# A four-layer graph kernel: first attention scores ahead of the last gathers, and the last layer in column halves

## The chip, the cores and the metric

The kernel runs on the 8 cores of one Trainium2 chip. Each core computes one batch element of eight; there is no traffic between cores. The metric is device microseconds of the slowest core, from a run of the whole program. The time of a kernel is the median of its runs.

## The reference

The input x is 8 x 1024 nodes x 64 features, with one 1024 x 1024 0/1 adjacency matrix `adj` with a full diagonal (its rows grow sparser with the node number). Four layers, each with a layer norm and a relu before it and a residual around it:

```python
h = relu(layernorm(x)); x = x + L0(h, H, adj)     # hyperedge attention
h = relu(layernorm(x)); x = x + L1(h, adj)        # three steps of neighbour sums and small products
h = relu(layernorm(x)); x = x + L2(h, adj)        # graph attention
h = relu(layernorm(x)); x = x + L3(h, adj)        # graph convolution

def gat_layer(x, graph, W, b):                    # L2: 8 heads of width 128, leaky relu, then one more layer to 64
    h = x @ W
    s = einsum('bnd,bmd->bnm', h, h) * graph
    s = where(s == 0.0, -1e16, s)
    return einsum('bnm,bmd->bnd', softmax(s, 2), h) + b

# L3
A_td = A + eye(n); dinv = rsqrt(sum(A_td, 1))
H = einsum('bmd,nm->bnd', X, dinv[:, None] * A_td * dinv[None, :])
X_p = einsum('bnd,kd->bnk', H, W)
```

## The kernel before

Names: P = 128 partitions, T = 8 tiles of 128 nodes, TT = 4, HALF = 512, F = 64. PSUM is eight banks of 512 fp32 columns. Feature-major tensors hold two node halves on 64 + 64 partitions; `half(par)` picks one of the two. The kernel is written by hand: each engine has its own instruction list, in the order of the code, and semaphores (`wait_ge`) tie them. Nothing reorders; what stands behind a waiting instruction waits too. TensorE multiplies, transposes and fills gaps with `unread(n, b)`: n matmuls of `ones` with `ones` that nobody reads (line 184, two records each). ScalarE and VectorE move results out of PSUM. GpSimd has no work in the stretches that change; the queue of SyncE issues the loads and the store.

**Third layer, first attention.** Rows of the adjacency matrix have few entries, so each group of 16 nodes attends over at most 128 gathered neighbours (COLS), in 32 blocks (BLOCKS). The gathers run as matmuls with one-hot selections, in 4 octets (OCTS) of 8 blocks; each octet has 4 sets, so there are 16 units u. `gathered(u)` (line 1397) is 12 matmuls into bank u % 6; ScalarE copies even units out (line 1535, semaphore xc_s), VectorE odd ones (line 1620, xc_v). `neighbours_turned(v)` (line 1409), 4 transposes, two for each octet and always an octet late, goes into bank 6 or 7 and is copied by ScalarE (even v, lines 1539, 1542) or VectorE (odd v, 1624, 1649). Then come 8 steps of 4 blocks. For step s: `scores(s)` on TensorE (16 matmuls of line 1427, 8 of line 1433, banks 0, 1 or 2, 3), `top(s, par)` on VectorE (negated maximum, line 1628), `weights(s, par)` on ScalarE (four exps with accumulated sums, line 1549), `normalised(s, par)` on VectorE (reciprocal 1634, scaling 1636), `weights_turned(s, par)` (four transposes, line 1444, bank 4 or 5, copied out by ScalarE, line 1558), `values(s)` (line 1457) and `sums_out(s)` on VectorE. Before the change no step starts until all octets are gathered: TensorE's order is the 16 units, scores(0), the last two turns, scores(1), filler, weights_turned(0, 0), filler, weights_turned(0, 1), and so on.

**Third layer, output attention.** After features, projection and `scores(t)` (line 1772), 8 tiles t each have a masked maximum on VectorE (1933), an exp over 1024 columns on ScalarE (1876), eight transposes `turned(t)` (1781) into banks 4 and 5, copied half by ScalarE (1881) and half by VectorE (1942), and `values(tt, js)` (1792), which needs both tiles of a pair. `sums_back` (1799) turns the sums, `attended` on VectorE (1958, 1960) applies them.

**Fourth layer.** In two halves i of four tiles: `statistics(i)` (VectorE, 1965 to 1972), `rooted(i)` (ScalarE, 1900), `normalised(i)` (VectorE, 1977 to 1984), `rows_turned(i)` (TensorE, 188), `rows_ready(i)` (ScalarE, 1906), `projected(i)` (TensorE, 1836, then the row scaling by `dinv` into `z3` on VectorE, 1992). Then `product(qs)` (line 283): for each tile q two matmuls of 512 columns, one for each partition half, into bank 3. VectorE scales the product by `dinvT` (2028), TensorE turns it back (200), VectorE adds `own3` (2037; own3 is made in 2014 and 2017), and SyncE stores the whole output (1732). Between, VectorE reduces safety tests (2021 to 2025), TensorE sums them over partitions (1857) and VectorE writes one integer flag (2030 to 2034). At the end each engine loads the flag (`value_load`, line 1720) and branches over a long general version of the third layer, which these inputs never need; TensorE, SyncE and ScalarE load it where their lists end, VectorE after its last sum. The branch, a drain and a barrier of all engines (line 2212) close the program.

## Time and profile before

| | |
|---|---|
| time, median of 3 runs | 240.5 us (240.29 to 242.3) |
| profiled execution | 241.16 us; span of its slowest core (core 6) 239.5 us |
| spans of the 8 cores | 236.6 to 239.5 us |
| busy | TensorE 91%, weight loads 65%, VectorE 70%, ScalarE 48%, GpSimd 14% |
| last adjacency reload before the fourth layer | 4 transfers issued from 175.1 to 176.4, waited for 13.9 us |
| store of the output, 256 KB | 3.1 us from issue to landing |

A span runs from the first to the last instruction of a core; the profiled execution takes 1.66 us more than the span of its slowest core. Busy TensorE does not mean useful TensorE: fillers count. Times in rows are microseconds from the span's start. An engine's row gives its start, its length from the first start to the last end in the row, line, operation, operands, count, and in brackets how long the engine stood idle before it and what released it. Neighbouring instructions overlap by about 0.1 us at their ends, so the pitch of a series is shorter than the length of one.

### The profile page before, as it was taken

To read this page: it belongs to the slowest core of one execution; us is meant where nothing else is said; L and a number is where in the kernel's file an instruction comes from. 1 tells how busy PE (TensorE), PEld (TensorE's weight loads), DVE (VectorE), ACT (ScalarE), POOL (GpSimd) and SP (SyncE) were. 2 spreads that over 40 slices of the span, in tenths; PEclk is the share of its full clock that TensorE was granted. 3 is DMA by queue.
4 is the path that set the end of the run, shared out by engine and by line. 5 is a ranking of instruction groups with operands and counts; after the bars stand their busy time and mean duration, and the time that the engine had idled before them with its cause. 6 is when DMAs were issued, how large, how long until landed. Compare 5 with 4: busy or idle time off the path is not lost.

```text
span 239.5 us, 6816 instructions; the slowest of 8 cores (236.6 to 239.5 us)
## 1 busy us (share of the span) xinstructions
PE 218.2 (91%) x2510; PEld 155.7 (65%) x2511; DVE 167.9 (70%) x429; ACT 115.5 (48%) x309; POOL 33.4 (14%) x64
## 2 busy tenths in 40 slices
PE   7969999999986999999989999999899987999981
PEld 7755644677876666668588877777565534688530
DVE  1775758879754798868986576888876678746532
ACT  2431172245242953413635479999966446554100
POOL 5320315866507000000000000000000000000000
PEclk9988769999999999999999999999999999999999
DMA  6999200000000792000000000000039700000001
GB/s 133 294 334 338 107 4 3 5 0 3 3 1 0 131 172 52 0 3 1 4 3 3 3 0 3 3 3 0 3 126 276 302 1 3 0 3 0 0 4 53
DMA packets 2054, 14.24 MB, mean 59 GB/s; under 512 B 224, under 2 KB 224, under 8 KB 736
## 3 DMA queue, kind: packets, MB, share of 16 engines
q1 hardware_dynamic: 1872, 11.64, 15.1%
q0 software_dynamic: 144, 2.10, 4.9%
q8 instruction: 23, 0.38, 0.7%
q14 instruction: 15, 0.12, 0.2%
HBM read 15.57 MB, written 0.26 MB: 66 GB/s over the span
## 4 chain that ended last, share of the span: by engine, by line
PE 53%; DVE 7%; issue 5%; ACT 2%; DVEq 0%; ACTq 0%
PE ps L1103 9%; PE ps L1397 4%; PE ps L1744 3%; PE ps L1792 3%; PE ps L1444 3%; PE ps L283 3%; PE ps L1300 3%; PE ps L1457 3%; PE ps L1427 3%; PE ps L1781 3%; DVE picks L1933 2%; PE ps L1772 2%; PE ps L1078 2%; PE ps L1364 2%; PE ps L1348 2%
## 5 line engine op out<-in xcount | busy, mean ns | idle before, releaser
L184 PE MATMUL ps<-ones 128*128 128x128 f32 x146 | 23.2, 310 | 2.3 <-POOL ones L454 1.5
L184 PEld LDWEIGHTS ps<-ones 128*128 128x128 f32 x146 | 21.0, 222 | 3.8 <-issue 3.7
L1549 ACT ACTIVATE adjM<-ps,nmax 128x128 f32<-128x128 f32 x64 | 22.6, 377 | 0.0
L1103 PE MATMUL ps<-adjT,hn 128*64 128x256 f32 x192 | 21.8, 382 | 0.0
L1103 PEld LDWEIGHTS ps<-adjT,hn 128*64 128x64 f32 x192 | 13.3, 137 | 7.4 <-issue 1.0
L490 POOL TENSOR_TENSOR dd<-dd,beta 128x640 f32<-128x640 f32 x8 | 10.9, 1372 | 23.4 <-DVE beta L941 14.6
L1549 ACT ACTIVATION_READ_ACCUMULATOR adjM<-ps,nmax 128x1 f32 x64 | 14.0, 218 | 0.0
L1318 DVE SCALAR_TENSOR_TENSOR picks<-picks 128x512 f32<-128x512 f32 x16 | 10.3, 687 | 3.9 <-PE ps L1744 2.8
L1444 PE MATMUL ps<-ident,adjM 128*128 128x128 f32 x64 | 10.0, 280 | 3.0 <-DVE adjM L1636 3.0
L1310 ACT ACTIVATE picks<-ps,w_s 128x512 f32<-128x512 f32 x16 | 10.1, 685 | 5.4 <-PE ps L1300 4.3
L1636 DVE TENSOR_TENSOR adjM<-adjM,rz 128x512 f32<-128x512 f32 x16 | 11.1, 693 | 1.7
L1628 DVE TENSOR_REDUCE nmax<-ps 128x4 f32<-128x512 f32 x16 | 10.9, 687 | 1.8 <-PE ps L1433 1.8
L497 POOL TENSOR_TENSOR ee<-ee,wgt 128x640 f32<-128x640 f32 x8 | 11.1, 1398 | 4.4 <-DVE ee L935 3.7
L1876 ACT ACTIVATE picks<-picks,ntop 128x1024 f32<-128x1024 f32 x8 | 9.2, 1146 | 4.5 <-DVE ntop L1937 4.4
L1397 PE MATMUL ps<-picks,p 128*64 128x248 bf16 (+1 forms) x192 | 11.0, 273 | 0.0
L1558 ACT ACTIVATE adjM<-ps 128x512 f32<-128x512 f32 x16 | 9.6, 600 | 2.3 <-PE ps L1444 2.3
L1933 DVE CUSTOM_DVE_ANT_0 picks<-ps,adj 128x1024 f32<-128x1024 f32 x8 | 9.8, 1225 | 1.2 <-DVE tick L1931 0.5
L1781 PE MATMUL ps<-ident,picks 128*128 128x128 f32 x64 | 8.6, 278 | 2.2 <-DVE picks L1942 1.3
L1397 PEld LDWEIGHTS ps<-picks,p 128*64 128x64 bf16 x192 | 10.2, 110 | 0.4 <-issue 0.3
L1444 PEld LDWEIGHTS ps<-ident,adjM 128*128 128x128 f32 x64 | 6.7, 140 | 5.7 <-issue 5.3
L599 PEld LDWEIGHTS ps<-G,sel 64*128 64x128 bf16 x240 | 7.5, 94 | 4.4 <-issue 4.2
L1781 PEld LDWEIGHTS ps<-ident,picks 128*128 128x128 f32 x64 | 6.8, 141 | 5.4 <-issue 5.2
(331 smaller groups left out, 483.7 us busy)
## 6 DMA issues: line engine op xcount, KB each, us to landing
adjT<-adj_t SPq DMA_DIRECT2D x8, 1024.0 KB, 13.6
adj<-adj_n POOLq DMA_DIRECT2D x1, 2048.0 KB, 15.7
w_s<-w SPq DMA_DIRECT2D x1, 1701.0 KB, 21.8
w_s<-w SPq DMA_DIRECT2D x1, 704.5 KB, 7.6
w_s<-w SPq DMA_DIRECT2D x1, 257.0 KB, 3.8
xs<-x SPq DMA_DIRECT2D x1, 256.0 KB, 3.7
out<-adj SPq DMA_DIRECT2D x1, 256.0 KB, 3.1
```

Source lines behind the costliest of these rows:

```text
L184: nc.tensor.matmul(bank[b][:, 0:P], ones[:, :], ones[:, :], start=True, stop=True)
L490: nc.gpsimd.tensor_tensor(dd[:, t % RING, :, :], dd[:, t % RING, :, :], beta[:, t, :].unsqueeze(2).to_broadcast([P, SLOTS, F]), ALU.mult)\
L497: nc.gpsimd.tensor_tensor(ee[:, t, :, :], ee[:, t, :, :], wgt[:, t, :].unsqueeze(2).to_broadcast([P, SLOTS, F]), ALU.mult)\
L1103: mm = nc.tensor.matmul(hid_in[a][half(par), :], hn[:, q, :], adjT[:, q, at:at + HALF // 2], start=False, stop=q == T - 1, skip_group_chec ...
L1318: nc.vector.scalar_tensor_tensor(leaky[:, i % 4, :], cat[:, i % 3, :], 0.01, cat[:, i % 3, :], ALU.mult, ALU.max).then_inc(h_["leaky"], 1)
L1397: mm = nc.tensor.matmul(bank[u % 6][half(par), 0:8 * cap], part[:, q, :], Sel[:, g0, 0:cap, :], start=q == q0 and j == 0, stop=q == q1 - 1 ...
L1444: mm = nc.tensor.transpose(bank[4 + par][:, i * P:(i + 1) * P], Pb[:, s % 2, par, i, :], ident[:, :])
L1549: nc.scalar.activation(Pb[:, s % 2, par, i, :], bank[2 * (s % 2) + par][:, i * COLS:(i + 1) * COLS], ACT.Exp, bias=top_g[:, s, par, i:i + ...
L1628: nc.vector.tensor_reduce(top_g[:, s, par, :], bank[2 * (s % 2) + par].rearrange("p (b c) -> p b c", b=WIDE), X, ALU.max, negate=True).the ...
L1636: nc.vector.tensor_tensor(Pb[:, s % 2, par, :, :], Pb[:, s % 2, par, :, :], rz[:, s, par, :].unsqueeze(2).to_broadcast([P, WIDE, COLS]), A ...
L1781: mm = nc.tensor.transpose(bank[4 + j // 4][:, j % 4 * P:(j % 4 + 1) * P], Po[:, t % 2, j * P:(j + 1) * P], ident[:, :])
L1933: nc.vector.tensor_tensor_reduce(U[:, t % 2, :], ps[:, b:b + 2, :].rearrange("p a n -> p (a n)"), adj16[:, t, :], 1.0, -3.0e38, ALU.mult, ...
```

## The change

**Early scores.** scores(0) moves ahead of the gathers of the last octet, which now use banks 2 to 5; it waits for the first two octets only. ScalarE's `weights(0, 0)` and `weights(0, 1)` go ahead of its copies of units 12 and 14; VectorE's `top(0, ·)` and `normalised(0, ·)` go between its copies. scores(1) goes ahead of the last two neighbour turns, weights_turned(0, 1) ahead of scores(2), and the fillers unread(3, 5) and unread(4, 4) are gone.

**Output attention.** values(2, first) moves from t = 6 to 7, values(2, second) behind turned(7), where unread(4, 3) stood; ScalarE's sums_out(0) moves from t = 7 to 6; the unread(2, 3) behind sums_back(1) is gone.

**Fourth layer.** The row scaling of the first four tiles moves from VectorE (one instruction) to ScalarE (four, each of 64 columns, with semaphore z3_s). The adjacency product, the scaling, the turn back, the sum and the store are each split into two halves of 256 columns (128 KB in the store); the product's second half uses bank 6. The test product stands between the halves. VectorE loads the flag ahead of the sums. The general version only has its counts changed (those hunks are left out, as are the bodies of functions that only move).

```diff
@@ -1260,6 +1260,11 @@
         TURN_BANKS = (3, 2)
         WIDE = 4
         STEPS = BLOCKS // WIDE
+        LAST_OCT = len(SETS) * (OCTS - 1)
+
+        def gather_bank(u):
+
+            return u % 6 if u < LAST_OCT else 2 + u - LAST_OCT
         Pb, PT = (adjM[:, 4 * i:4 * i + 4, :].rearrange("p q n -> p (q n)").bitcast(fp32)
                   .rearrange("p (d a b c) -> p d a b c", d=2, a=2, b=WIDE) for i in range(2))
         sums, rz = (sb(n, [P, STEPS, 2, WIDE], scope=l2) for n in ("sums", "rz"))
@@ -1388,13 +1393,14 @@
                     elif u == 5:
                         eng.wait_ge(v_["dinv_s"], 1)
                     elif u >= 6:
-                        eng.wait_ge(q_["xc_s"] if u % 2 == 0 else q_["xc_v"], (u - 6) // 2 + 1)
+                        before = u - 6 if u < LAST_OCT else u - 4
+                        eng.wait_ge(q_["xc_s"] if u % 2 == 0 else q_["xc_v"], before // 2 + 1)
                     (q0, q1), cap = SETS[s], CAPS[s]
                     for q in range(q0, q1):
                         for j, part in enumerate((p1, p2, p3)):
                             for par in range(2):
                                 g0 = (q * 2 + par) * OCTS + o
-                                mm = nc.tensor.matmul(bank[u % 6][half(par), 0:8 * cap], part[:, q, :], Sel[:, g0, 0:cap, :],
+                                mm = nc.tensor.matmul(bank[gather_bank(u)][half(par), 0:8 * cap], part[:, q, :], Sel[:, g0, 0:cap, :],
                                                       start=q == q0 and j == 0, stop=q == q1 - 1 and j == 2)
                     mm.then_inc(q_["gathered"], 1)
 
@@ -1408,18 +1414,15 @@
                     for i in range(WIDE):
                         mm = nc.tensor.transpose(bank[6 + v % 2][:, i * P:(i + 1) * P], Xc[:, v * WIDE + i, :], ident[:, :])
                     mm.then_inc(q_["vt"], 1)
-                for o in range(OCTS):
-                    for s in range(len(SETS)):
-                        gathered(len(SETS) * o + s)
-                    if o >= 1:
-                        for i in range(2):
-                            neighbours_turned(2 * (o - 1) + i)
 
                 def scores(s):
                     if s == 0:
                         eng.wait_ge(v_["rep"], T)
-                        eng.wait_ge(q_["xc_s"], len(SETS) // 2 * OCTS - 1)
-                        eng.wait_ge(q_["xc_v"], len(SETS) // 2 * OCTS - 1)
+                        eng.wait_ge(q_["xc_s"], 4)
+                        eng.wait_ge(q_["xc_v"], 4)
+                    if s == 1:
+                        eng.wait_ge(q_["xc_s"], LAST_OCT // 2 + 1)
+                        eng.wait_ge(q_["xc_v"], LAST_OCT // 2 + 1)
                     if s >= 2:
                         eng.wait_ge(q_["weights"], 2 * WIDE * (s - 1))
                     for i in range(WIDE):
@@ -1459,19 +1462,23 @@
                                                   start=True, stop=True)
                     mm.then_inc(q_["values"], 1)
 
-                scores(0)
+                for o in range(OCTS):
+                    if o == OCTS - 1:
+                        scores(0)
+                    for s in range(len(SETS)):
+                        gathered(len(SETS) * o + s)
+                    if o >= 1:
+                        for i in range(2):
+                            neighbours_turned(2 * (o - 1) + i)
+                scores(1)
                 for i in range(2):
                     neighbours_turned(2 * (OCTS - 1) + i)
                 for s in range(STEPS + 1):
-                    if s == 1:
-                        unread(3, 5)
                     if s >= 1:
                         weights_turned(s - 1, 1)
-                    if s + 1 < STEPS:
+                    if s >= 1 and s + 1 < STEPS:
                         scores(s + 1)
-                    if s == 0:
-                        unread(4, 4)
-                    elif s == STEPS - 1:
+                    if s == STEPS - 1:
                         eng.wait_ge(q_["weights"], 2 * WIDE * s)
                         eng.wait_ge(q_["ot_v"], STEPS // 2)
                         features(0)
@@ -1528,8 +1535,29 @@
...
                 for o in range(OCTS):
-                    for u in range(len(SETS) * o, len(SETS) * (o + 1), 2):
+                    for i in range(2):
+                        u = len(SETS) * o + 2 * i
+                        if o == OCTS - 1:
+                            weights(0, i)
                         eng.wait_ge(q_["gathered"], u + 1)
                         dst, src = gathered_to(u)
                         nc.scalar.activation(dst, src, ACT.Copy).then_inc(q_["xc_s"], 1)
...
-                for s in range(STEPS + 1):
+                for s in range(1, STEPS + 1):
                     if s < STEPS:
                         weights(s, 0)
-                    if 1 <= s <= STEPS:
-                        weights_turned(s - 1, 1)
+                    if s == 1:
+                        weights_turned(0, 0)
+                    weights_turned(s - 1, 1)
                     if s < STEPS:
                         weights(s, 1)
                         weights_turned(s, 0)
...
-                for par in range(2):
-                    top(0, par)
+                for o in range(OCTS):
+                    if o == 1:
+                        checked()
+                    if o == OCTS - 1:
+                        for par in range(2):
+                            top(0, par)
+                    for i in range(2):
+                        u = len(SETS) * o + 2 * i + 1
+                        eng.wait_ge(q_["gathered"], u + 1)
+                        dst, src = gathered_to(u)
+                        nc.vector.tensor_copy(dst, src).then_inc(q_["xc_v"], 1)
+                        if o == OCTS - 1 and i == 0:
+                            normalised(0, 0)
+                    if o >= 1:
+                        eng.wait_ge(q_["vt"], 2 * o)
+                        dst, src = turned_to(2 * o - 1)
+                        nc.vector.tensor_copy(dst, src).then_inc(q_["vt_v"], 1)
+                normalised(0, 1)
+                top(1, 0)
                 eng.wait_ge(q_["vt"], 2 * OCTS)
                 dst, src = turned_to(2 * OCTS - 1)
                 nc.vector.tensor_copy(dst, src).then_inc(q_["vt_v"], 1)
-                for s in range(STEPS + 2):
+                top(1, 1)
+                for s in range(1, STEPS + 2):
@@ -1728,10 +1746,11 @@
                 eng.wait_ge(h_["adj"], 16 * (T // CHUNK))
-                eng.wait_ge(c_["sum"], 1)
-                eng.dma_start(out, res[:, :, :]).then_inc(c_["stored"], 16)
+                for a in range(2):
+                    eng.wait_ge(c_["sum"], a + 1)
+                    eng.dma_start(out[:, half_tiles(a), :], res[:, half_tiles(a), :]).then_inc(c_["stored"], 16)
                 need["sync"] = flag(eng)
-                eng.wait_ge(c_["stored"], 16)
+                eng.wait_ge(c_["stored"], 32)
@@ -1813,16 +1832,14 @@
                         values(1, first)
                     elif t == 6:
                         values(1, second).then_inc(h_["values"], 1)
+                    elif t == 7:
                         values(2, first)
-                    elif t == 7:
-                        values(2, second)
                         sums_back(0)
                     turned(t)
-                unread(4, 3)
+                values(2, second)
                 values(3, range(T)).then_inc(h_["values"], 1)
                 unread(2, 3)
                 sums_back(1)
-                unread(2, 3)
@@ -1837,27 +1854,43 @@
-                def product(qs):
+                def product(qs, a):
                     for q in qs:
-                        mm = adjacency_product(bank[3], z3, q)
+                        for par in range(2):
+                            at = par * HALF + a * HALF // 2
+                            mm = nc.tensor.matmul(bank[(3, 6)[a]][half(par), half_columns(a)], z3[:, q, :],
+                                                  adjT[:, q, at:at + HALF // 2], start=q == 0, stop=q == T - 1)
                     return mm
+
+                def products(qs):
+                    for a in range(2):
+                        product(qs, a)
+
+                def last_back(a):
+                    eng.wait_ge(c_["scaled"], a + 1)
+                    for tt in (2 * a, 2 * a + 1):
+                        mm = nc.tensor.transpose(bank[(4, 2)[a]][:, columns_of(tt)], o3[:, columns_of(tt)], ident[:, :])
+                    mm.then_inc(c_["back"], 1)
                 rows_turned(0)
                 unread(2, 3)
                 projected(0)
                 unread(3, 3)
                 eng.wait_ge(h_["adj"], 16 * (T // CHUNK))
+                eng.wait_ge(c_["z3_s"], TT)
+                products(range(0, 2))
+                rows_turned(1)
+                products(range(2, 3))
+                projected(1)
+                products(range(3, 4))
                 eng.wait_ge(c_["z3"], 1)
-                product(range(0, 3))
-                rows_turned(1)
-                product(range(3, 4))
-                projected(1)
-                eng.wait_ge(c_["z3"], 2)
-                product(range(4, T)).then_inc(c_["product"], 1)
+                product(range(4, T), 0).then_inc(c_["product"], 1)
                 eng.wait_ge(h_["worst"], 1)
                 nc.tensor.matmul(bank[0][0:1, 0:5], ones[:, 0:1], bad[:, :], start=True, stop=True)\
                     .then_inc(h_["bad"], 1)
-                eng.wait_ge(c_["scaled"], 1)
-                transpose_back(bank[4], o3).then_inc(c_["back"], 1)
+                product(range(4, 6), 1)
+                last_back(0)
+                product(range(6, T), 1).then_inc(c_["product"], 1)
+                last_back(1)
                 need["tensor"] = flag(eng)
 
@@ -1890,8 +1923,9 @@
                     if t + 1 < T:
                         weights(t + 1)
                     else:
+                        nc.scalar.preload_act_table(ACT.Sqrt)
+                    if t == T - 2:
                         sums_out(0)
-                        nc.scalar.preload_act_table(ACT.Sqrt)
                     turned(t)
@@ -1904,9 +1938,18 @@
...
+                def scaled_rows(i):
+                    if i == 0:
+                        eng.wait_ge(v_["dinv"], 1)
+                    eng.wait_ge(c_["z"], i + 1)
+                    for t in range(i * TT, (i + 1) * TT):
+                        nc.scalar.activation(z3[:, t, :], bank[(2, 7)[i]][:, t * F:(t + 1) * F], ACT.Copy,
+                                             scale=dinv[:, t:t + 1]).then_inc(c_["z3_s"], 1)
                 rooted(0)
                 sums_out(1)
                 rows_ready(0)
+                scaled_rows(0)
                 rooted(1)
                 rows_ready(1)
                 need["scalar"] = flag(eng)
...
@@ -2006,11 +2048,11 @@
                 statistics(0)
                 normalised(0)
                 attended(1)
-                projected(0)
                 statistics(1)
                 normalised(1)
                 projected(1)
-                eng.wait_ge(c_["z3"], 2)
+                eng.wait_ge(c_["z3"], 1)
+                eng.wait_ge(c_["z3_s"], TT)
                 nc.vector.tensor_tensor(own3[:, :, :], z3[:, :, :], per_feature(dinv), ALU.mult)\
                     .then_inc(c_["own_term"], 1)
...
-                eng.wait_ge(c_["product"], 1)
+
+                def last_scaled(a):
+                    eng.wait_ge(c_["product"], a + 1)
+                    cols = half_columns(a)
+                    nc.vector.tensor_tensor(o3[:, cols], bank[(3, 6)[a]][:, cols], dinvT[:, cols], ALU.mult)\
+                        .then_inc(c_["scaled"], 1)
+
+                def last_sum(a):
+                    eng.wait_ge(c_["back"], a + 1)
+                    cols = half_columns(a)
+                    nc.vector.tensor_tensor(late[4][:, cols], late[3][:, cols], bank[(4, 2)[a]][:, cols], ALU.add)\
+                        .then_inc(c_["sum"], 1)
                 eng.wait_ge(v_["dinv_s"], 1)
-                nc.vector.tensor_tensor(o3[:, :], bank[3], dinvT[:, :], ALU.mult).then_inc(c_["scaled"], 1)
+                last_scaled(0)
                 eng.wait_ge(h_["bad"], 1)
                 st.did(nc.vector.tensor_reduce(badrow[:, :], bank[0][0:1, 0:5], X, ALU.max))
                 st.wait()
                 st.did(nc.vector.tensor_scalar(badrow[:, :], badrow[:, :], 1.0, None, ALU.min))
                 st.wait()
                 nc.vector.tensor_copy(flags[0:1, 1:2], badrow[:, :]).then_inc(h_["flags"], 1)
+                need["vector"] = flag(eng)
                 eng.wait_ge(c_["base"], 1)
-                eng.wait_ge(c_["back"], 1)
-                nc.vector.tensor_tensor(late[4], late[3], bank[4], ALU.add).then_inc(c_["sum"], 1)
-                eng.wait_ge(c_["sum"], 1)
-                need["vector"] = flag(eng)
+                last_sum(0)
+                last_scaled(1)
+                last_sum(1)
```

## Rows read from the trace of the kernel before

**Rows 1.** Busy us by stretch: PE, PEld, DVE, ACT, POOL; then granted clock, DMA.
```profile
150.00:160.00 10.00, 9.29 (x118) 7.41 (x117) 8.94 (x18) 9.33 (x44) 0.00 (x0) 1.00 0.01 3
193.00:200.00 7.00, 4.74 (x30) 2.59 (x28) 5.87 (x15) 4.21 (x7) 0.00 (x0) 1.00 0.00 1
```
**Rows 2.** TensorE in order of time, last gathers to steady attention.
```profile
132.38 2.81 PE L1397 MATMUL ps<-picks,p 128*64 128x248 bf16 x48
...
136.15 1.16 PE L1427 MATMUL ps<-adjT,Y 64*128 64x128 f32 x16
...
137.71 1.04 PE L1409 MATMUL ps<-ident,adjT 128*128 128x128 f32 x8
...
140.25 1.11 PE L184 MATMUL ps<-ones 128*128 128x128 f32 x8
...
147.56 0.63 PE L1444 MATMUL ps<-ident,adjM 128*128 128x128 f32 x4 [0.23 <-DVE adjM L1636]
...
151.62 0.63 PE L1444 MATMUL ps<-ident,adjM 128*128 128x128 f32 x4 [0.23 <-DVE adjM L1636]
```
**Rows 3.** ScalarE in order of time, and a piece of the chain of waits.
```profile
138.41 0.60 ACT L1542 ACTIVATE adjT<-ps 128x512 f32<-128x512 f32 x1 [1.94 <-PE ps L1409]
...
142.85 1.51 ACT adjM L1549 x8
```
**Rows 4.** VectorE in order of time, first attention step.
```profile
137.75 1.29 DVE L1628 TENSOR_REDUCE nmax<-ps 128x4 f32<-128x512 f32 x2 [0.74 <-PE ps L1433]
...
140.79 0.69 DVE L1636 TENSOR_TENSOR adjM<-adjM,rz 128x512 f32<-128x512 f32 x1
```
**Rows 5.** TensorE in order of time, from output attention to the end.
```profile
211.53 2.22 PE L1792 MATMUL ps<-picks,Y 128*64 128x128 f32 x32
...
218.35 1.97 PE L1792 MATMUL ps<-picks,Y 128*64 128x128 f32 x32 [0.16 <-issue]
...
222.64 0.68 PE L1836 MATMUL ps<-w_s,adj 128*128 128x128 f32 x4 [0.18 <-ACT adj L1906]
...
229.54 3.65 PE L283 MATMUL ps<-adjT,adj 128*64 128x512 f32 x16 [0.68 <-DVE adj L1992]
...
234.20 0.63 PE L200 MATMUL ps<-ident,adj 128*128 128x128 f32 x4 [0.89 <-DVE adj L2028]
```
**Rows 6.** VectorE in order of time, fourth layer.
```profile
220.47 0.43 DVE L1984 SCALAR_TENSOR_TENSOR adj<-adj,ln_std 128x256 f32<-128x256 f32 x1 [0.17 <-DVE ln_std L1981]
...
223.44 0.42 DVE L1992 TENSOR_TENSOR adj<-ps,dinv 128x256 f32<-128x256 f32 x1 [1.02 <-PE ps L1836]
...
226.23 0.43 DVE L1984 SCALAR_TENSOR_TENSOR adj<-adj,ln_std 128x256 f32<-128x256 f32 x1 [0.17 <-DVE ln_std L1981]
...
228.97 0.42 DVE L1992 TENSOR_TENSOR adj<-ps,dinv 128x256 f32<-128x256 f32 x1 [2.31 <-PE ps L1836]
...
231.42 0.15 DVE L2025 TENSOR_SCALAR bad<-bad 128x1 f32<-128x1 f32 x1
...
233.37 0.69 DVE L2028 TENSOR_TENSOR adj<-ps,dinvT 128x512 f32<-128x512 f32 x1 [1.79 <-PE ps L283]
...
234.94 0.69 DVE L2037 TENSOR_TENSOR adj<-adj,ps 128x512 f32<-128x512 f32 x1 [0.33 <-PE ps L200]
```
**Rows 7.** A ScalarE group (busy, mean ns) and a stretch of 256-column products.
```profile
L765 ACT ACTIVATE sc<-sc,nmx 128x64 f32<-128x64 f32 x8 | 2.7, 333 | 0.0
...
80.03 7.13 PE L1103 MATMUL ps<-adjT,hn 128*64 128x256 f32 x64
```
**Rows 8.** The end: store, flag load, drains (ns min/median/max, first and last start).
```profile
235.70 0.35 SPq L1732 DMA_DIRECT2D out<-adj  x1
...
L1720 DVEq TENSOR_LOAD <-flags x1: 326/326/326, 235.8 to 235.8; - x1
...
L2212 PEldq DRAIN  x1: 73/73/73, 238.8 to 238.8; - x1
L2212 DVEq DRAIN  x1: 42/42/42, 239.3 to 239.3; - x1
```

46 lines of the change are left out of this document (17 added, 29 removed).

## The prediction

> **What bounds the kernel now.** I read the chain of waits first; it runs mostly through TensorE, with short pieces of the other engines between. Then the busy times by stretch: in steady attention TensorE is busy 9.3 of 10 us and ScalarE 9.3 too, at the full granted clock (1.00, the 2.4 GHz level) [rows 1]. So a gain has to come from places where the chain leaves TensorE or TensorE runs filler. There are two near the change. At the start of the third layer's attention the last gathers run from 132.38, scores of step 0 from 136.15 to 137.7, and then TensorE fills with matmuls on `ones` (8 records at 140.25, 6 more at 142) while ScalarE makes the first weights [rows 2]. And from 211 to the end the work is one narrow chain through TensorE, ScalarE and VectorE [rows 5, 6].
>
> All times below are in the profiled execution (span 239.5, time 241.16). Its time lies 0.66 above the median of the three runs, 240.5; the sum is made on it and the same difference is then taken from the median.
>
> **Early scores.** Work is moved, not added: scores(0), 16 + 8 records in 1.56 us (136.15 to 137.71), goes ahead of the last octet's four gathers; banks 2 to 5 replace 0 to 3 for those gathers so that scores can hold 0 and 1. The gathers wait for evacuations of units 8 to 11, long done. Seven filler matmuls go. Scheduling it out from the rows, each term with its row:
> - TensorE: scores(0) 132.4 to 133.95; four gathers (2.74 us) to 136.7; turns 4 and 5 (1.02) to 137.7; scores(1) to 139.25; turns 6 and 7 to 140.3 [rows 2].
> - VectorE's first maximum starts 1.60 after the scores do (137.75 against 136.15) [rows 2, 4], so 134.0 to 134.65.
> - ScalarE, now the queue that decides: four exps with their reads take 1.51 to the end, of which about 0.1 overlaps the next instruction; a 512 or 248 column evacuation takes 0.60, pitch 0.5 [rows 3]. So weights(0,0) 134.75 to 136.15, evacuation 136.65, weights(0,1) 138.05, two evacuations 139.05, wait for turn 6 to 139.9, its copy 140.4, weights(1,0) 141.8, the two turned copies 142.8, weights(1,1) ending 144.3.
> - VectorE normalises in 1.0 (reciprocal, pitch 0.28, then the 0.69 scaling) [rows 4], TensorE follows 0.25 later: the fourth turn of weights starts at 145.6.
>
> Before it starts at 147.56, and from there the loop repeats in 4.06 to 4.1 us (147.56, 151.62) [rows 2]. The loop's own order is untouched, so the lead of **1.95** stays, through the adjacency reload (issued at the last values, landed 14 us later, over 30 us before its use). Behind the exps on ScalarE now wait the evacuations of units 12 and 14: TensorE needs 12 at 137.7 (scores(1)) and 14 at 139.25 (turn 6), and both are in by 136.65 and 138.55. Bounds: if the chain slipped by one evacuation at each of two places, 1.95 less 1.0; if ScalarE had no wait for turn 6 (0.85), 2.3. I take 1.95, the schedule's own value.
>
> **Last attention tiles.** values(2, first) moves from step 6 to 7 and values(2, second) behind turned(7), so the turn of tile 6 no longer stands behind 1.02 us of products, and the copy of sums(0) is earlier on ScalarE. Path: five blocks of 1.02 (half of the 32 records at 211.53), one pair of transposes 0.34, and values(3) 1.97 give 219.0; before it is 218.35 + 1.97 = 220.3 [rows 5]. VectorE's copy of turned(7) follows TensorE's end at 216.0 and is done when values(2, second) is (217.0): no wait. Gain 1.3. From here to the projection is 2.3 us before (220.3 to 222.64) [rows 5]; two fillers go (4 records, pitch 0.11 [rows 2]), 0.4 less: projected(0) at 220.9, done 221.6. VectorE's normalised(0), 220.47 + 0.43 before [rows 6], comes 1.2 sooner, 219.7, and its reader starts at 219.9: still covered.
>
> **Row scaling on ScalarE.** One 0.42 us VectorE instruction becomes four 128x64 activations with a column scale. This form has no row. From below, the 4-column activations at about 0.3; from above, 0.38 of the 128x128 exp; nearest is the 64-column exp, 333 ns [rows 7]. Four pipelined at 0.24 pitch: 1.05 (0.95 to 1.25), 0.65 worse on the way to TensorE: first product 222.9. But VectorE stood idle 1.02 before its version [rows 6] and need not now: statistics(1) starts at 221.1 instead of 223.8, and normalised(1) ends at 223.95 instead of 226.66. TensorE multiplies two tiles (4 x 0.44, the pitch of 256-column products [rows 7]) till 224.65 and finds it ready. With VectorE's version the first product would start 0.6 earlier and then wait for normalised(1) until 225.1, 0.45 later than this. So here the slower engine wins by 0.45. The Trainium skill, "ScalarE: Activation LUTs", Rules for kernel authors, says to put a multiply on VectorE; its What ACT_TABLE_LOAD costs section prices such an activation at 280 ns + 0.833 ns a column, 333 ns at 64 columns, with which the 64-column row agrees. By the rule the edit alone is a loss of 0.6 and the total would be 3.7 instead of 4.3; the idle before the VectorE row is why I don't follow it. The square-root table costs nothing more: copies already run between the roots without a load; if one were needed each way, 1.28 each.
>
> **Products in halves.** 512 columns become 2 x 256: 0.88 a tile against 0.91 in the final stretch (3.65 for 4 tiles) [rows 5, 7]: no cost. Then: rows_turned(1) to 225.0, tile 2 225.9, projected(1) 226.5, tile 3 227.35, tiles 4 to 7 of half 0 229.1. VectorE's safety test ends 2.6 after projected's scaling starts (228.97 to 231.57) [rows 6], now 226.7 + 2.6 = 229.3, so the small test product waits 0.35: a new wait, since before it had 1.5 us to spare. Tiles 4, 5 of half 1 to 230.4, transposes 230.8, tiles 6, 7 to 231.65. VectorE scales half 0 meanwhile (0.42), makes the flag, loads it (326 ns) [rows 8] and adds half 0 until 231.7; scaled(1) 231.95 to 232.4, transposes 232.9, last sum ends at **233.45**. Before: 234.94 + 0.69 = 235.63 [rows 6]. Only half of scaling, transposing and adding stays behind the last product.
>
> **The end.** Before, VectorE loads the flag after the sum (235.8) and drains at 239.3; TensorE, done at 234.8, drains at 238.8, and the store lands 3.1 after 235.70 [rows 8]. The branch over the unused part costs each engine 3 to 4 us wherever the load is. After: VectorE 233.45 + 3.3 = 236.7; TensorE 232.9 + 4.0 = 236.9; the store 233.5 + 3.1 + 0.2 = 236.8. Half a store isn't in the trace; between 0 and 3.1, I take 3.1, as it can't win past TensorE's drain anyway. End 237.1 with the closing barrier, **2.4** less. The first half's store is issued 1.7 us earlier and out of the way.
>
> **Sum.** 1.95 + 2.4 = 4.35: 236.8 against 241.16, **236.2** against the median.
>
> **Rivals.**
> - *The last layer turns into waits.* The test product stands between the halves, so every delay of VectorE now holds TensorE; ScalarE's four copies stand before the second root. If a table load pair (2.6 us) or a slip of that size arises, the last layer gives nothing: 240.5 - 1.95 = 238.5. For: the margins are 0.1 to 0.35 us. Against: the copies between roots now run without a load. Chance 0.09.
> - *ScalarE bounds the early scores*, it being 93% busy in steady state [rows 1], and the lead is lost: 240.5 - 2.4 = 238.1. Against: it idles 1.94 before 138.41 and half of the gather stage [rows 3]. Chance 0.06.
> - *Slower: the clock.* Thirteen fillers go, nine of them in gaps. If the granted clock fell to the 1.2 GHz level at about 219, some 11 us of matmul till 232 would double, 236.2 + 8 to 11, about 245; it decides once more than 4.3 us of matmul run at half. Against: after the change TensorE waits only 0.7 at a time there, and from 193 to 200, with TensorE busy 4.7 of 7 us, the granted clock stayed 1.00 [rows 1]. The Trainium skill, "TensorE: Matmul & The Clock Gate", What's actually happening, says that throttled is the default and activity releases it; by that fillers could matter. Chance 0.04.
> - *It doesn't do what it says* (the order in each queue comes out the same for the path): 240.5. Chance 0.02.
>
> **Numbers.** Forecast 0.79, its own range 235.1 to 237.6 (early scores 1.0 to 2.3, the rest 1.9 to 3.0, runs scattered by 0.3 or so). Leaving out the slower case, no change and half of the others, the range is 235.0 to 238.2. A measurement tells 1% (2.4 us) from no change. Faster (below 238.1): 0.79 + 0.04; within 1%: 0.13; slower 0.04.
>
> **What would show it.** Right: fourth turn of weights at about 145.6 with ScalarE unbroken from 134.7; no filler at 140; values(3) ending 3.3 earlier in absolute time; first product 1.05 behind the ScalarE copies' start; 256-column products at 0.44; last sum at about 231.5. Wrong: a wait of TensorE on the test product above 0.5, a table load among the copies, a first product waiting on something else, a granted clock below 1 after 132, or TensorE's drain more than 4.2 after its last transpose.

## The result and the profile after

The changed kernel takes 237.07 us (median of 4 runs, 236.7 to 237.53) against 240.39 for the kernel before on the same chip; ratio 0.9871, 95% interval 0.9842 to 0.9899, so 2.4 to 3.8 us less, 3.3 by the medians. The forecast was 236.2. The profiled execution took 237.53 us, its slowest core (core 4) 236.0, the eight cores 233.0 to 236.0. The cores of one execution reach the gathers 2 to 5 us apart, in every kernel here. In part this is the granted clock, which before 36 us stood at 0.50 for 10 us on core 4 here (gathers at 122.1) and for 3 us on core 6 (119.2). The change doesn't touch that part. Times below are therefore steps between two marks of one core, and where a table gives them, the median of eight cores.

The page of the kernel after: the line of busy times and the group of the filler (line, engine, operation, operands, count, then busy us and mean ns, idle time before it); below them the filler of the kernel before.

```profile
PE 214.2 (91%) x2516; PEld 154.1 (65%) x2517; DVE 167.4 (71%) x430; ACT 116.3 (49%) x313; POOL 33.8 (14%) x64
...
L184 PE MATMUL ps<-ones 128*128 128x128 f32 x120 | 19.3, 314 | 2.3 <-POOL ones L454 1.6
```
```profile
L184 PE MATMUL ps<-ones 128*128 128x128 f32 x146 | 23.2, 310 | 2.3 <-POOL ones L454 1.5
```

TensorE is busy 91% of the span, as before, and the share doesn't show the gain: 4.0 us of busy time went (218.2 before), 3.9 of them filler, and 3.5 us of span.

**Early scores.** TensorE of the kernel after in order of time, core 4. This core runs 0.18 us earlier than core 6 of the kernel before at this point, by the start of the gathers.

```profile
132.20 1.16 PE L1430 MATMUL ps<-adjT,Y 64*128 64x128 f32 x16
...
133.85 2.81 PE L1403 MATMUL ps<-picks,p 128*64 128x248 bf16 x48
...
140.06 1.04 PE L1447 MATMUL ps<-ident,adjM 128*128 128x128 f32 x8
...
145.58 0.63 PE L1447 MATMUL ps<-ident,adjM 128*128 128x128 f32 x4 [0.72 <-DVE adjM L1636]
```

Scores of step 0 stand ahead of the last 48 gather records, the filler at 140 [rows 2] is gone, and the fourth turn of weights starts at 145.58 where it was 147.56.

**ScalarE there**, same core, in order of time.

```profile
134.59 0.37 ACT L1544 ACTIVATE adjM<-ps,nmax 128x128 f32<-128x128 f32 x1 [2.06 <-DVE nmax L1628]
...
135.98 0.62 ACT L1563 ACTIVATE adjT<-ps 128x248 f32<-128x248 f32 x1
136.37 0.36 ACT L1544 ACTIVATE adjM<-ps,nmax 128x128 f32<-128x128 f32 x1
...
139.88 0.60 ACT L1570 ACTIVATE adjT<-ps 128x512 f32<-128x512 f32 x1 [1.10 <-PE ps L1415]
```

From 134.59 ScalarE has no gap until it waits 1.10 for the turn of neighbours: that is its slack. A copy between exps costs 0.39 (135.98 to 136.37). The lead holds to the last values (50.9 against 52.7 in the table below), so the rival in which ScalarE bounds this stage and the lead is lost is out.

**The end of the third layer and the fourth**, TensorE, core 4 after.

```profile
213.81 3.10 PE L1811 MATMUL ps<-picks,Y 128*64 128x128 f32 x48
...
218.78 0.68 PE L1853 MATMUL ps<-w_s,adj 128*128 128x128 f32 x4 [0.18 <-ACT adj L1940]
219.30 0.83 PE L184 MATMUL ps<-ones 128*128 128x128 f32 x6
220.63 1.95 PE L1861 MATMUL ps<-adjT,adj 128*64 128x256 f32 x16 [0.50 <-ACT adj L1947]
222.51 0.44 PE L188 MATMUL ps<-ident,adj 128*128 128x128 f32 x2
222.88 1.08 PE L1861 MATMUL ps<-adjT,adj 128*64 128x256 f32 x8
...
224.54 2.81 PE L1861 MATMUL ps<-adjT,adj 128*64 128x256 f32 x24
227.89 0.19 PE L1888 MATMUL ps<-bad,ones 128*1 128x5 f32 x2 [0.54 <-DVE bad L2067]
228.01 1.08 PE L1861 MATMUL ps<-adjT,adj 128*64 128x256 f32 x8
229.03 0.44 PE L1872 MATMUL ps<-ident,adj 128*128 128x128 f32 x2
229.40 1.08 PE L1861 MATMUL ps<-adjT,adj 128*64 128x256 f32 x8
231.17 0.41 PE L1872 MATMUL ps<-ident,adj 128*128 128x128 f32 x2 [0.69 <-DVE adj L2072]
```

Three things are to be seen. The products now come in five pieces; from start to start (or end) they take 1.88, 1.02, 2.8, 1.02 and 1.05, together 7.7 us. The test product (L1888) holds TensorE 0.54 us. And of the tail only one small transpose pair waits for VectorE, 0.69.

VectorE of the same stretch:

```profile
224.72 0.42 DVE L2034 TENSOR_TENSOR adj<-ps,dinv 128x256 f32<-128x256 f32 x1 [2.72 <-PE ps L1853]
225.67 0.69 DVE L2056 TENSOR_TENSOR adj<-adj,dinv 128x512 f32<-128x512 f32 x1 [0.53 <-DVE adj L2034]
...
227.59 0.15 DVE L2067 TENSOR_SCALAR bad<-bad 128x1 f32<-128x1 f32 x1
...
231.68 0.42 DVE L2078 TENSOR_TENSOR adj<-adj,ps 128x256 f32<-128x256 f32 x1 [0.66 <-PE ps L1872]
```

The idle of 0.53 ahead of `own3` (L2056) is what makes the safety test (L2067) late for TensorE. The row scaling on ScalarE, and the store in halves with its issues and, from the page, the median of its landing:

```profile
219.56 0.93 ACT L1947 ACTIVATE adj<-ps,dinv 128x64 f32<-128x64 f32 x4 [0.92 <-PE ps L1853]
```

```profile
L1751 SPq DMA_DIRECT2D out<-adj x2: 344/344/344, 230.1 to 232.2; - x2
...
DMA to landing us min/median/max: 1.7/2.4/3.2
```

The first half lands 1.7 us after its issue, the second 3.2 us: 128 KB take no less than the 256 KB of before (3.1). The drains of SyncE and TensorE at the end (ns, then first and last start):

```profile
L2265 SPq DRAIN  x1: 7/7/7, 235.6 to 235.6; - x1
L2265 PEldq DRAIN  x1: 73/73/73, 235.7 to 235.7; - x1
```

SyncE, which waits for the store, and TensorE, which comes out of the branch, end some 0.1 us apart.

The steps of the two kernels and of all experiments, medians over the eight cores of the profiled execution, in us (projected(0) is the first projection of the fourth layer):

| kernel | gathers to last step's values | to end of values(3) | to projected(0) | to last sum | to end of span |
|---|---|---|---|---|---|
| before | 52.7 | 45.34 | 2.32 | 12.98 | 3.89 |
| after | 50.9 | 43.96 | 1.88 | 13.32 | 3.71 |
| e4_after, the same kernel again | 50.9 | 43.96 | 1.88 | 13.32 | 3.55 |
| e1_scores | 50.9 | 45.38 | 2.32 | 12.98 | 4.48 |
| e2_tiles | 52.7 | 43.96 | 1.88 | 12.98 | 3.97 |
| e3_last | 52.7 | 45.34 | 2.32 | 13.32 | 3.77 |
| e7_scale_vector | 50.9 | 43.96 | 1.88 | 13.65 | 3.59 |
| e11_whole | 50.9 | 43.97 | 1.88 | 12.90 | 4.05 |
| e6_one_wait | 50.9 | 43.96 | 1.88 | 12.90 | 3.53 |
| e5_test_early | 50.9 | 43.97 | 1.88 | 12.71 | 3.79 |
| e12_test_first | 50.9 | 43.96 | 1.88 | 12.56 | 3.88 |
| e10_one_store | 50.9 | 43.96 | 1.87 | 13.32 | 3.83 |
| e8_no_branch | 50.9 | 43.96 | 1.88 | 13.32 | 2.10 |
| e9_no_fill | 50.9 | 43.97 | 1.87 | 14.90 | 4.45 |

After against before: -1.8, -1.38, -0.44, **+0.34**, -0.18, together -3.5. The first two are the moved work (in the first with seven fillers gone too) and the third the filler that stood on the path; the rewritten fourth layer is a loss up to the last sum. The middle three columns agree on the eight cores of a kernel to 0.07 us (apart from e9), the first to 0.2, so they tell tenths apart that the times can't. The last column doesn't: it differs by up to 1.6 us between cores, and by 0.16 between two executions of the changed kernel, so the -0.18 is no more than that.

### The profile page after: what moved, and what is told of

The parts are those of the page before. It is cut to its first block, busy times and chain, and to the rows that moved or that the text cites. A ratio compares the mean times of both kernels' runs of the same rounds, so it can differ in the third digit from the quotient of the medians.

```text
span 236.0 us, 6841 instructions; the slowest of 8 cores (233.0 to 236.0 us)
## 1 busy us (share of the span) xinstructions
PE 214.2 (91%) x2516; PEld 154.1 (65%) x2517; DVE 167.4 (71%) x430; ACT 116.3 (49%) x313; POOL 33.8 (14%) x64
## 4 chain that ended last, share of the span: by engine, by line
PE 48%; DVE 9%; issue 6%; ACT 4%; DVEq 0%; ACTq 0%
PE ps L1103 9%; PE ps L1403 5%; PE ps L1763 3%; PE ps L1811 3%; PE ps L1430 3%; PE ps L1305 3%; PE ps L1800 3%; ACT adjM L1544 2%; PE ps L1861 2%; DVE picks L1976 2%; PE ps L1791 2%; PE ps L1447 2%; DVE adjM L1636 2%; PE ps L1078 2%; PE ps L1369 2%
## 5 line engine op out<-in xcount | busy, mean ns | idle before, releaser
L184 PE MATMUL ps<-ones 128*128 128x128 f32 x120 | 19.3, 314 | 2.3 <-POOL ones L454 1.6
L184 PEld LDWEIGHTS ps<-ones 128*128 128x128 f32 x120 | 17.5, 225 | 3.8 <-issue 3.7
L1103 PEld LDWEIGHTS ps<-adjT,hn 128*64 128x64 f32 x192 | 13.3, 137 | 7.4 <-issue 1.0
## 6 DMA issues: line engine op xcount, KB each, us to landing
adj<-adj_n POOLq DMA_DIRECT2D x1, 2048.0 KB, 16.2
```

The costliest lines, as they stand in the source:

```text
L184: nc.tensor.matmul(bank[b][:, 0:P], ones[:, :], ones[:, :], start=True, stop=True)
L1103: mm = nc.tensor.matmul(hid_in[a][half(par), :], hn[:, q, :], adjT[:, q, at:at + HALF // 2], start=False, stop=q == T - 1, skip_group_chec ...
```

## Experiments

The kernel before was run beside each group of experiments and took 240.39 (with the result above), 240.60 (e1 to e4), 240.51 (e5, e7, e8, e11) and 240.55 (e6, e9, e10, e12). The changed kernel was run beside the first two groups alone. The ratios in brackets are against the kernel before; against the changed kernel (0.9842 to 0.9899) only the intervals of e8, e9 and the three parts stand apart, and the rest is read from the steps.

**Which part brings what.** Three kernels carry one part of the change each; e4_after is the changed kernel run beside them.

```diff
 e1_scores: kernel before with the third layer's first attention as in the change
+ scores(0) ahead of octet 3, scores(1) ahead of the last turns, weights(0, .) ahead of units 12 and 14
 e2_tiles: kernel before with the output attention as in the change
- values(2, first) at t == 6, values(2, second) at t == 7
+ values(2, first) at t == 7, values(2, second) after turned(7); sums_out(0) at t == T - 2
- unread(4, 3); the second unread(2, 3)
 e3_last: kernel before with the fourth layer and the store as in the change
+ scaled_rows(0); product(qs, a); last_back(a); last_scaled(a); last_sum(a); flag ahead of last_sum(0)
```

> Only the early scores of the third layer; everything behind them is the kernel before. Theory: the parts add, and the lead seen in the changed kernel at the fourth turn of weights (1.8 us) reaches the end: 240.4 - 1.8 = 238.6, with no step behind it changed in length. Rival: ScalarE is the bound and the lead is eaten again before the last values (the stretch from the fourth turn to the last values grows by as much): 240.4. If the whole gain of the change came from here: 237.1.

> Only the moves in the output attention (products of pair 2 behind the turn of tile 7, the copy of the first sums one step earlier, two filler groups gone). Theory from comparing the two traces: 1.5 us sooner at the end of the last values and 0.35 for the filler, so 240.4 - 1.85 = 238.55. The prediction said 1.3 + 0.4 = 1.7. Rival: the fourth layer is bound by VectorE, so an earlier start is lost there: above 239.8.

> Only the fourth layer's part: row scaling of four tiles on ScalarE, product, scaling, turn back, sum and store in two halves, flag loaded ahead of the sums. Theory from comparing the traces: first projection to last sum took 12.99 us before and takes 13.32 after, so this part gives nothing: 240.4 + 0.3 = 240.7. The prediction's sum had it at 2.4 - 1.7 = 0.7 sooner: 239.7. Rival: it gains when alone and loses only behind the other two parts, which would show as a stretch near 12.3.

> The changed kernel itself beside its three parts. If the parts add, its gain is the sum of the three, about 3.3 us: 237.1. If they overlap (a wait of one hides behind another) the sum of the three is over 4 us while this stays at 3.3.

Beside a kernel before of 240.60: e1_scores 239.95 (0.9976, 0.9955 to 0.9996), e2_tiles 238.84 (0.994, 0.9919 to 0.996), e3_last 240.76 (1.0013, 0.9994 to 1.0032), e4_after 237.29 (0.9876, 0.9856 to 0.9896). So the last layer, new form and all, is worth nothing by itself: it loses 0.34 us up to the last sum, and the 0.1 less behind it is within the spread of that column. e2 holds its 1.8 us in full in the steps (1.38 + 0.44) and in the time (1.8). e1 holds 1.8 in the steps but only 0.65 in the time (0.1 to 1.1). So up to the last sum the parts add, while their times add to 2.3 where the whole gains 3.3. The table says where the rest of e1 is: 4.48 from the last sum to the end instead of 3.89, and 5.0 to 5.2 on four cores. The page of e1_scores, its list of DMA issues (count, KB, median us to landing):

```profile
out<-adj SPq DMA_DIRECT2D x1, 256.0 KB, 4.5
```

The same store as before the change lands after 4.5 to 4.7 us on four cores and after 2.9 to 3.4 on the others. The DMA records tell the two kinds of core apart. The profile lists packets of the kind `instruction` on two queues of their own. Here are those of queue 8 in e1_scores over the 3.3 us from just before the last sum, on core 1 (231.4 to 234.7), a late one, and on core 3 (232.9 to 236.2):

```profile
q8 instruction: 2, 0.03, 7.6%
```
```profile
q8 instruction: 1, 0.02, 1.8%
```

Over all kernels of the table (14 executions, 112 cores) the count goes with the end without an exception. With one such packet of 16 KB from 0.3 us before the last sum to 3 us behind it (94 cores) the end comes 3.3 to 4.2 us after it; with two (10 cores: four of e1, five of e9, one of e11) 4.4 to 5.2; with none (the eight of e8, without the branch) 2.1 to 2.2. That is a count of what goes together, and no run changes the packets alone. But the price of the end is not a constant that a change upstream leaves alone.

**Is it the branch that ends the kernel?** e8_no_branch leaves out the general version of the third layer, the flag loads and the branch, for every engine.

```diff
- need["tensor"] = flag(eng)      (and of SyncE, ScalarE, VectorE)
- the general version that the branch jumps over
```

> The changed kernel with the general version of the third layer, the flag loads and the branches left out (these inputs never take it). In the changed kernel a core ends 3.6 to 3.9 us after its last sum: the second half's store lands 2.8 to 3.2 us after its issue, though the first half, the same 128 KB, lands in 1.7 to 2.1; TensorE drains 4.3 after its flag load. Theory: the fetch of the instructions behind the branch, on the same 16 DMA engines, delays the store's completion; without it the second half lands in about 1.8 too and the end comes about 2.1 after the last sum: 237.2 - 1.6 = 235.6. Rival: the second half is slow for another reason (its own write, or all cores storing at once): it still lands in about 3, TensorE's drain drops out, and the end is 3.3 after the last sum: 236.8.

235.46 us (0.9788, 0.9759 to 0.9817), 1.6 less than the changed kernel; the end comes 2.10 after the last sum, the 2.1 of the theory and not the 3.3 of the rival. The same line's store and SyncE's drain in this kernel:

```profile
L1751 SPq DMA_DIRECT2D out<-adj x2: 343/344/344, 229.5 to 231.7; - x2
...
DMA to landing us min/median/max: 1.8/1.8/1.8
```

```profile
L2092 PEldq DRAIN  x1: 440/440/440, 230.7 to 230.7; - x1
...
L2092 SPq DRAIN  x1: 7/7/7, 233.5 to 233.5; - x1
```

TensorE drains at once instead of 4.1 us after its last transpose, and both halves land in 1.8 us. So the unused code costs twice: each engine's way over it, and, for the store that is in flight meanwhile, 1.4 us more until it counts as landed. The Trainium skill, "Advanced Engine Details and Errata", Control Flow Timing, puts a compare-and-branch at about 108 ns; the rows here show 4.1 us on TensorE from its last transpose to its drain, the flag load (0.3 us) and one branch across the whole unused version included, and the measurement decides. That the fetch of the instructions beyond the branch takes the time and delays the store fits these rows. It also fits the packets of the kind `instruction`: on core 4 of the changed kernel four start between the last sum and TensorE's drain, 40 KB in all, and in e8 none does. But no run separates fetching from the jump itself, or from the flag load.

**Do the halves pay?** e11_whole keeps the change but for the halves: 512-column products in one bank, one scaling, one set of transposes, one sum, one store.

```diff
- for a in range(2): product(qs, a)
+ for q in qs: mm = adjacency_product(bank[3], z3, q)
- last_back(0); product(range(6, T), 1); last_back(1)
+ transpose_back(bank[4], o3)
```

> The changed kernel with product, scaling, turn back, sum and store whole again; row scaling stays on ScalarE, the flag load stays ahead of the sum, early scores and output attention stay. The stretch from first projection to last sum was 12.98 before and is 13.32. The prediction gave the halves about 0.9 (half of the scaling, turning and adding of 0.69, 0.63 and 0.69). If the halves gain and the ScalarE scaling loses, this stretch is longer than 13.32 (13.9 or so). If the halves cost (product blocks broken up, test product between them), it is shorter: about 12.7, and the time 237.2 - 0.5 = 236.7.

236.93 us (0.9856, 0.9815 to 0.9896), 12.90 against 13.32 to the last sum. TensorE's last stretch:

```profile
223.91 4.51 PE L283 MATMUL ps<-adjT,adj 128*64 128x512 f32 x20
228.35 0.19 PE L1888 MATMUL ps<-bad,ones 128*1 128x5 f32 x2
229.37 0.63 PE L200 MATMUL ps<-ident,adj 128*128 128x128 f32 x4 [0.83 <-DVE adj L2080]
```

One piece of five tiles takes 4.5 us; all products take 7.3, against 7.7 in halves, and the test product waits for nothing, since it stands behind all of them. So the halves cost 0.4 in the products, 0.66 for the test product with its wait (228.01 less 227.35) and 0.37 for the pair of transposes between the last pieces, 1.43 in all; behind the last product they shorten scaling, transposing and adding from 2.65 us to 1.65. Halves as the change has them lose 0.4; in time that is under what the runs can tell. That is not the last word on halves: see e12_test_first below.

**Where does the test product's wait come from?** Two edits. e5_test_early puts the three reductions of the safety test, ready long before, ahead of projected(1) on VectorE. e6_one_wait takes one of the two waits ahead of `own3` away (ScalarE's scaling is implied by the other).

```diff
 e5_test_early
+ worst, bad (three instructions)
  projected(1)
- worst, bad
 e6_one_wait
  eng.wait_ge(c_["z3"], 1)
- eng.wait_ge(c_["z3_s"], TT)
  nc.vector.tensor_tensor(own3...
```

> The changed kernel with VectorE's three small safety reductions moved from behind own3 into its 2.7 us of idle before the second row scaling. In the changed kernel TensorE's test product waits 0.54 us for them between the two halves of the product. Theory: that wait goes and nothing takes its place: stretch from first projection to last sum 13.32 - 0.5 = 12.8, time 236.7. Rival: the last sum is bound by VectorE (flag, first sum, second scaling), so the wait moves there and the stretch stays at 13.3, time 237.2.

> The changed kernel with one of VectorE's two waits ahead of own3 gone (that on ScalarE's row scaling of the first half, long past by then). Theory: the 0.53 us of idle between projected(1)'s scaling and own3 is 0.17 for the result of the instruction before and some 0.35 for the second wait; it shrinks to 0.17, the safety test ends 0.36 sooner, the test product waits 0.15 to 0.2 instead of 0.54, and from projected(0) to the last sum it takes 12.95 to 13.0 us instead of 13.32: about 236.7. Rival: the idle has another cause, since the kernel with the test ahead of projected(1) keeps both waits and shows only 0.17 there; then 0.53 stays, 13.3 us and 237.1 stay.

e5_test_early: 236.36 us (0.9821, 0.9791 to 0.9851), 12.71 to the last sum. e6_one_wait: 236.4 us (0.9835, 0.9805 to 0.9866), 12.90. VectorE in e6_one_wait, and TensorE in e5_test_early:

```profile
224.08 0.42 DVE L2034 TENSOR_TENSOR adj<-ps,dinv 128x256 f32<-128x256 f32 x1 [2.73 <-PE ps L1853]
224.61 0.69 DVE L2055 TENSOR_TENSOR adj<-adj,dinv 128x512 f32<-128x512 f32 x1
```

```profile
224.47 2.81 PE L1861 MATMUL ps<-adjT,adj 128*64 128x256 f32 x24
227.21 0.19 PE L1888 MATMUL ps<-bad,ones 128*1 128x5 f32 x2
227.33 1.08 PE L1861 MATMUL ps<-adjT,adj 128*64 128x256 f32 x8
```

Without the second wait `own3` starts 0.53 after the scaling instead of 0.95, and 0.42 is what the last sum gains; TensorE's wait shrinks from 0.54 to 0.12. The kernel before and e7 below, with one wait each, also have 0.53. So the wait that I had put at 0.35 is made longer by a semaphore wait that was long fulfilled. But e5 keeps both waits and `own3` follows there after 0.59 (its idle is 0.17). A second wait therefore doesn't always cost 0.42; what differs in e5 is that VectorE had idled 1.95 instead of 2.7 and that three instructions stand elsewhere. That stays open; what is shown is that removing it here gains the full 0.42. With the test ahead of projected(1), TensorE has no wait at all.

**And the test product itself?** e12_test_first adds to e5 that the small product stands ahead of tile 3's.

```diff
  projected(1)
+ eng.wait_ge(h_["worst"], 1); matmul(bank[0][0:1, 0:5], ones, bad)
  products(range(3, 4))
  product(range(4, T), 0)
- eng.wait_ge(h_["worst"], 1); matmul(bank[0][0:1, 0:5], ones, bad)
```

> The version with the safety test ahead of projected(1) on VectorE, and now its small product on TensorE ahead of tile 3's products as well, instead of between the two halves of tiles 4 and on. Theory: the 0.19 us product and the change of kind around it leave the stretch between the halves but stay on TensorE, so the sum of TensorE's work is the same and only the first half's scaling comes 0 to 0.1 later: 12.65 to 12.75 from projected(0) to the last sum, 236.3, the same as the version before it. Rival: every change of kind between products costs about 0.1, so that one fewer of them between the halves gives 12.5 to 12.6, 236.1; and if the test product waited for VectorE in its new place, 12.9 or more.

12.56 us to the last sum, on every core within 0.02: the rival's number, and my theory of no difference was wrong. TensorE:

```profile
226.41 0.19 PE L1885 MATMUL ps<-bad,ones 128*1 128x5 f32 x2
226.54 3.67 PE L1861 MATMUL ps<-adjT,adj 128*64 128x256 f32 x32
230.14 0.44 PE L1872 MATMUL ps<-ident,adj 128*128 128x128 f32 x2
```

Four tile equivalents in one piece take 3.6 us from start to start; in e5 the same work is two pieces, 2.74 and 1.02, so a break costs about 0.16. The pieces of all lengths in these kernels say the same: 1.02, 1.88, 2.74 and 3.60 us for 2, 4, 6 and 8 halves of a tile are 0.43 for each and 0.16 for each piece. With the test product out of the way the halves pay: 12.56 against the 12.90 of e11_whole, where it also holds nothing up. The time, 237.0 us (0.984, 0.9797 to 0.9883, runs from 235.86 to 238.76), doesn't show 0.15: in its profiled execution one core started the gathers 3 us later than the median of the eight. By the steps this is the shortest fourth layer, 0.76 below the changed kernel's; by the times it and the versions e5, e6 and e10 can't be told apart.

**Scaling on VectorE.** e7_scale_vector puts the row scaling back.

```diff
- scaled_rows(0)                       (ScalarE)
  attended(1)
+ projected(0)                         (VectorE)
  statistics(1)
...
- eng.wait_ge(c_["z3"], 1)             (VectorE, ahead of own3)
- eng.wait_ge(c_["z3_s"], TT)
+ eng.wait_ge(c_["z3"], 2)
```

> The changed kernel with the row scaling of the first four tiles back on VectorE, in one instruction ahead of statistics(1); the order on TensorE stays. The prediction: first product 0.6 sooner, then a wait of TensorE for normalised(1) of about 1.1, 0.45 later in all: stretch from first projection to last sum 13.75, time 237.6. Rival, by the rule that multiplies belong on VectorE: the stretch is 0.4 shorter, 12.9, time 236.8.

237.29 us (0.9862, 0.9831 to 0.9893), which the time can't tell from the changed kernel; 13.65 against 13.32 to the last sum. TensorE:

```profile
218.64 0.68 PE L1853 MATMUL ps<-w_s,adj 128*128 128x128 f32 x4 [0.18 <-ACT adj L1940]
...
220.00 1.95 PE L1861 MATMUL ps<-adjT,adj 128*64 128x256 f32 x16
222.80 0.41 PE L188 MATMUL ps<-ident,adj 128*128 128x128 f32 x2 [0.85 <-DVE adj L2026]
```

The first product starts 1.36 after the projection instead of 1.85, half a microsecond sooner, and then TensorE waits 0.85 for normalised(1). That is the trade as foretold: the second rows_turned starts 4.16 after the projection instead of 3.73, 0.43 later. To the last sum the net is 0.33, but this edit also takes one of the two waits ahead of `own3` away. Against e6_one_wait, which has one wait too (12.90), the scaling on VectorE is 0.75 slower.

**The store.** e10_one_store keeps the halves but stores once behind the second sum.

```diff
- for a in range(2): wait_ge(c_["sum"], a + 1); dma_start(out half a)
+ wait_ge(c_["sum"], 2); dma_start(out, res)
```

> The changed kernel with one store of 256 KB behind the second sum instead of two halves. Theory: the store is not what ends the kernel, the branch of each engine over the unused general version is; the store lands about 3.1 us behind the last sum as before the change, the drains end 3.7 behind it: 237.1, no difference. Rival: the split is worth the half's transfer time, the whole store lands up to 1.3 us later than the second half and the kernel ends later, 237.5 to 238.4.

236.59 us (0.984, 0.9808 to 0.9873), 3.83 behind the last sum against 3.71 and 3.55 in the two executions of the changed kernel: splitting the store is worth 0.1 to 0.3 by the step, which is within its spread, and nothing in the time. The rival, up to 1.3 later, is out.

**The fillers that stayed.** e9_no_fill leaves out the last seven filler matmuls (14 records of the kernel after; my count of nine in the text below is wrong).

```diff
- unread(2, 3)      (ahead of sums_back(1))
- unread(2, 3)      (ahead of projected(0))
- unread(3, 3)      (behind projected(0))
```

> The changed kernel without the last nine fillers between values(3) and the first product. Clock theory: with them TensorE is at work up to the products; without them the granted clock falls below 1.00 somewhere after 219 and products cost up to twice as much: 240 or more. Rival, mine: the clock stays 1.00 in that stretch; then only fillers that stand on the path count. The sums' transposes come 0.2 sooner but ScalarE's copies set the next steps, so 0 to 0.4 us: 236.7 to 237.1, with 13.3 from projected(0) to the last sum.

239.68 us (0.997, 0.9951 to 0.9988): 2.6 more than the changed kernel, so the rival, which was my own view, failed and the clock theory held, for these fillers. Stretches of e9_no_fill, core 0, then of the kernel after, core 4 (busy us of TensorE, its weight loads, VectorE, ScalarE, GpSimd; granted clock; DMA share; GB/s):

```profile
216.00:219.00 3.00, 1.31 (x8) 0.94 (x8) 2.11 (x8) 1.21 (x5) 0.00 (x0) 0.96 0.00 0
219.00:225.00 6.00, 5.45 (x24) 2.98 (x26) 1.52 (x9) 1.08 (x4) 0.00 (x0) 0.50 0.00 0
```

```profile
216.00:219.00 3.00, 2.82 (x31) 2.34 (x28) 2.05 (x9) 1.06 (x3) 0.00 (x0) 1.00 0.00 0
219.00:225.00 6.00, 5.50 (x44) 3.74 (x45) 2.69 (x14) 1.61 (x6) 0.00 (x0) 1.00 0.00 0
```

TensorE of e9_no_fill, core 0:

```profile
217.69 0.68 PE L1852 MATMUL ps<-w_s,adj 128*128 128x128 f32 x4 [0.62 <-ACT adj L1937]
219.55 3.68 PE L1860 MATMUL ps<-adjT,adj 128*64 128x256 f32 x16 [1.17 <-ACT adj L1944]
```

Both kernels keep TensorE busy 5.5 of 6 us from 219, but at 0.50 (the 1.2 GHz level) it gets through 24 records instead of 44: two tiles take 3.68 instead of 1.95. Ahead of the fall it was busy 1.31 of 3 us, with waits of 0.62, 0.62 and 1.17, where the fillers make that 2.82 of 3. The level came back near 225. It fell on five of the eight cores: core 0 took 16.2 from projected(0) to the last sum, the other four, where the low level lasted half as long, 14.9 to 15.0, and the three cores that kept 1.00 took 13.3. So by the steps the clock costs 1.6 us on four cores and 2.9 on one. Not all of the 2.6 in the time need be the clock's: behind the last sum e9 takes 4.4 to 4.9 on five cores (cores 3 and 5 among them, which kept their clock), and these are the five with the second instruction packet. And the step ahead of projected(0) is 1.87 with or without the fillers: they cost nothing on the path and hold the clock. The Trainium skill, "TensorE: Matmul & The Clock Gate", What's actually happening, says that activity is what releases the throttle; the trace agrees, 1.00 with filler and 0.50 without.

## Why the prediction was near, and where it missed

- **Early scores, 1.95: right, 1.8 measured.** The fourth turn starts at 145.58, forecast 145.6 for a core that is 0.18 later, so by the same clock it came 0.16 late; ScalarE ran unbroken from 134.6, and its wait for the turn was 1.10 against the 0.85 of the schedule. Where the 0.15 went isn't shown.
- **Output attention, 1.3: right, 1.38.** The estimate took the 32-record block at its length (1.97) and not at its pitch (1.90); nothing waits.
- **Fillers, 0.4: right, 0.44.**
- **Row scaling on ScalarE: right, sizes a little off.** 0.93 instead of 1.05; VectorE's version comes to the second rows_turned 0.43 later, against 0.45, the mechanism as told. To the last sum it is 0.33, or 0.75 with the waits ahead of `own3` alike.
- **Products in halves at no cost: wrong.** This is the term that failed most. I had 0.44 for each tile and half, 7.04 in all; they take 7.7. The pitch was right (0.43), but every piece adds 0.16, from a return from a transpose, a projection or the test product, and the halves make five pieces out of three. Sixteen at 0.43 and five pieces at 0.16 give the 7.7. The row of a steady stretch [rows 7] has no such breaks. The single-tile piece of the kernel before, 1.0 us from start to start for a tile that takes 0.9 in a long one, was there to be read:

```profile
227.14 1.08 PE L283 MATMUL ps<-adjT,adj 128*64 128x512 f32 x4
```

- **Test product, 0.35: mis-sized, 0.54.** By the second semaphore wait ahead of `own3`, whose cost I had left out, 0.42 here. Without it the wait is 0.12, since TensorE itself comes 0.4 later than I had it: two misses that partly cancel. A wait above 0.5 here was one of the prediction's own signs of being wrong.
- **Last layer and end, 0.7 less: wrong in sign up to the last sum.** The forecast had 12.55 from projected(0) to the last sum; it took 13.32. The products give 0.65 of the 0.77, the wait 0.2, the faster scaling takes 0.15 back, and 0.07 is left over. Behind the last sum, 3.65 was forecast, 3.7 is the median. So for this layer the first rival, in which it turns into waits and gives nothing, came true in what it gave, though for the most part by the breaks and not by waits, and without a table load. It had priced that at 2.4 us, with the output attention lost too.
- **The store at 3.1 for a half: right in size, not in kind.** The first half lands in 1.7; the second takes 3.2, and 1.8 where there is no branch (e8). I took 3.1 as an upper bound, not knowing this: that it fits is luck.
- **The clock: right that it stays, wrong in why.** I took it to be safe since 4.7 of 7 us busy had kept 1.00 [rows 1] and priced the fall at 8 to 11 us. The change keeps the fillers that matter; without them it fell on five cores, with waits of 0.6 to 1.2 us ahead of it. The price by the steps was 1.6 to 2.9 us, since the 1.2 GHz level lasted some 6 us on core 0 and half of that on the others, not the 11 us of matmul that I had in it.

The sum: 1.8 + 1.38 + 0.44 - 0.34 + 0.18 = 3.46 against 4.35. Of the 0.9 that is missing, 0.86 is the last layer with the end and 0.15 the early scores; the output attention and its filler brought 0.12 more. The time came near because the three upstream terms were right, not because the last layer was.
